# First feed-forward: new order of rows on four engines, and of the front of the next attention beside its last rows

**Trace summary.** The page is one execution under the profiler, slowest core; times in us unless marked ns, Lnnn a source line. Parts: engine busy times, 40 slices in busy tenths (PEclk is TensorE's granted clock), DMA queues, the critical chain, the costliest instruction groups (busy, mean ns, idle before and its releaser), DMA issues.

```text
span 1035.6 us, 14053 instructions
## 1 busy us (share of the span) xinstructions
PE 891.5 (86%) x4440; PEld 656.7 (63%) x4440; DVE 696.0 (67%) x1544; ACT 567.0 (55%) x1443; POOL 460.0 (44%) x398
## 2 busy tenths in 40 slices
PE   4889799998899899999779666999714999999897
PEld 2557677886788678877535454656403767676586
DVE  7784986688767777422577455888497666666554
ACT  3334455555564556566668453333256676767653
POOL 0105555464644645330067425999531545454000
PEclk9999999999999899999999776999755999999999
DMA  6101000100001000030220002000020000000000
GB/s 218 31 0 36 16 26 16 46 16 26 16 18 44 1 26 16 30 129 1 100 117 2 0 32 72 24 21 18 3 78 15 6 7 6 6 7 1 1 8 33
DMA packets 15935, 32.87 MB, mean 32 GB/s; under 512 B 5888, under 2 KB 9216, under 8 KB 14848
## 3 DMA queue, kind: packets, MB, share of 16 engines
q1 hardware_dynamic: 15872, 32.08, 9.1%
HBM read 31.03 MB, written 1.05 MB: 31 GB/s over the span
## 4 chain that ended last, share of the span: by engine, by line
PE 57%; DVE 19%; POOL 8%; ACT 7%; issue 7%; DVEq 1%; ACTq 1%; POOLq 0%; DMA 0%; SPq 0%
PE ps L1800 9%; PE ps L2143 4%; PE ps L1830 4%; POOL ish L670 4%; PE ps L1793 4%; PE ps L1815 4%; PE ps L1857 4%; PE ps L2178 3%; PE ps L2232 3%; PE ps L2151 2%; PE ps L1834 2%; PE ps L1873 2%; PE ps L2035 2%; PE ps L1844 2%; DVE df L1261 2%
## 5 line engine op out<-in xcount | busy, mean ns | idle before, releaser
L1800 PE MATMUL ps<-yhi,whi 128*128 128x512 f32 x192 | 87.9, 458 | 13.6 <-DVEq L1279 7.2
L1800 PE MATMUL ps<-yhi,wlo 128*128 128x512 f32 x192 | 76.8, 400 | 0.0
L1800 PE MATMUL ps<-ylo,whi 128*128 128x512 f32 x192 | 76.7, 399 | 0.0
L1137 ACT ACTIVATE p<-ps,negm 128x128 f32<-128x128 f32 (+1 forms) x128 | 52.9, 424 | 40.2 <-DVE negm L1690 40.2
L707 POOL TENSOR_TENSOR ish<-ish,tabs 128x512 f32<-128x512 f32 x28 | 35.6, 1271 | 87.8 <-DVE ish L1709 87.8
L541 POOL TENSOR_TENSOR rshq<-rshq,tabqs 128x512 f32<-128x512 f32 x16 | 20.5, 1281 | 116.3 <-DVE rshq L1278 116.3
L512 POOL TENSOR_TENSOR nf<-nf,nb 128x256 f32<-128x256 f32 x24 | 22.9, 954 | 106.8 <-DVE db L1235 106.8
L1690 DVE TENSOR_REDUCE negm<-ps 128x1 f32<-128x128 f32 (+1 forms) x128 | 39.7, 352 | 42.8 <-PE ps L2145 42.8
L1092 ACT ACTIVATE ps<-ps 128x384 f32<-128x384 f32 x64 | 25.6, 422 | 67.8 <-PE ps L2106 67.8
L1815 PE MATMUL ps<-wo,ot 128*128 128x256 f32 x256 | 60.7, 380 | 0.7 <-ACT ot L797 0.7
L792 ACT ACTIVATE pta<-ps 128x512 f32<-128x512 f32 x32 | 19.1, 598 | 72.2 <-PE ps L1844 72.1
(11 more groups left out here) (334 smaller groups left out, 2854.7 us busy)
## 6 DMA issues: line engine op xcount, KB each, us to landing
wst<-in_wset SPq DMA_DIRECT2D x16, 384.0 KB, 2.9
hw<-in_hw SPq DMA_DIRECT2D x1, 4608.0 KB, 14.6
ust<-in_w SPq DMA_DIRECT2D x3, 1024.0 KB, 5.0
wvst<-in_wv SPq DMA_DIRECT2D x4, 512.0 KB, 3.8
wo<-in_wo SPq DMA_DIRECT2D x8, 256.0 KB, 2.6
wtern<-in_w SPq DMA_DIRECT2D x2, 1024.0 KB, 5.8
wi<-in_wi SPq DMA_DIRECT2D x16, 128.0 KB, 2.0
kt<-in_kt SPq DMA_DIRECT2D x4, 256.0 KB, 4.6
```

The source lines that it names most:

```text
L1137: act.activation(p1[h][:, cols], score_bank[h][:, cols], ACT.Exp, bias=negm1[h][:, q:q + 1], accum_out=sums1[h][:, q:q + 1]).then_inc(a_ex ...
L1800: last = pe.matmul(out_[:, :], wt[x][:, c, mt * P:(mt + 1) * P], yt[:, c, w * HALF:(w + 1) * HALF], start=(m == 0), stop=(m == 5))
```

**Starting point.**

| | before |
|---|---|
| time, median of 3 (lowest to highest) | 1039.13 us (1037.33 to 1041.29) |
| time of the profiled execution, its span | 1037.35 us, 1035.6 us |
| PE, PEld busy | 891.5 us (86%), 656.7 us (63%) |
| DVE, ACT, POOL busy | 696.0 us (67%), 567.0 us (55%), 460.0 us (44%) |
| first feed-forward and front | from 509.7 to about 634 us of the span |
| in that stretch (124.3 us): PE, DVE, ACT, POOL busy | 87.5, 75.3, 78.0, 60.7 us |

**Reference program.**

```python
def activation_quant(x):
    scale = 127.0 / jnp.clip(jnp.max(jnp.abs(x), axis=-1, keepdims=True), EPS, None)
    return jnp.clip(jnp.round(x * scale), -128.0, 127.0) / scale
def bitlinear(x, w, b):
    xq = activation_quant(x)
    wq = weight_quant(w)
    return jnp.einsum('bsd,fd->bsf', xq, wq) + b
h = bitlinear(x, w1, b1)
h = jax.nn.gelu(h, approximate=False)
h = layernorm(h, gamma, beta)
return bitlinear(h, w2, b2)
...
qr = _rmsnorm(hidden_states @ q_a_w.T, q_a_ln_w)
ckv = hidden_states @ kv_a_w.T
c_kv, k_pe = (ckv[..., :KVR], ckv[..., KVR:])
k_pe = _rope(k_pe[:, :, None, :], cos, sin)
ik = _layernorm(hidden_states @ idx_wk_w.T, idx_kn_w, idx_kn_b)
iw = hidden_states @ idx_wproj_w.T * IH ** (-0.5)
```

**Patch.** In the feed-forward the loops of all four engines run from -4, with the up side of row i + 4 beside the long row i, and each engine's order within an iteration changes. GpSimd takes the root of row i + 1 ahead of the passes of row i, and the front's first root ahead of those of row 7. VectorE makes y right after the wait for GpSimd's passes. The latent products move with the rows. The front's first three rounds stand inside the iterations of rows 5 to 7 (before, one stood there), and its remaining rounds have a new order on TensorE, VectorE and ScalarE. No instruction is added or removed.

```diff
--- before.py
+++ after.py
@@ -336,7 +336,7 @@
 
         FIRST_SUMS = ((ps[4], ps[5]), (ps[6], ps[7]))
 
-        LATENT = {3: (0,), 4: (1,), 5: (2, 3), 6: (4, 5), 7: (6, 7)}
+        LATENT = {-1: (0,), 0: (1, 2), 1: (3, 4), 2: (5, 6), 3: (7,)}
 
         def skewed(eng, body, chain=None, k=0):
 
@@ -603,13 +603,21 @@
                 ch.step(gp.tensor_tensor(hb[t % 4][:, :], hb[t % 4][:, :], gamb[:, :], ALU.mult))
                 gp.tensor_tensor(hb[t % 4][:, :], hb[t % 4][:, :], betb[:, :], ALU.add).then_inc(e_beta, 1)
 
-            for i in range(NT + 2):
-                if 0 <= i - 1 < NT:
-                    affine(i - 1)
-                if i < NT:
-                    inverse_root(i)
-                if 0 <= i - 2 < NT:
-                    x_plus_bias(i - 2)
+            def front_root(t):
+
+                gp.wait_ge(f_bn, t + 1)
+                gp.tensor_tensor(fs[t % 4][:, 7:10], fs[t % 4][:, 4:7], half[:, 0:3], ALU.pow).then_inc(f_rstd, 1)
+
+            inverse_root(0)
+            for i in range(NT):
+                if i + 1 < NT:
+                    inverse_root(i + 1)
+                else:
+                    front_root(0)
+                if i:
+                    x_plus_bias(i - 1)
+                affine(i)
+            x_plus_bias(NT - 1)
             gp.sem_inc(phase, 1)
 
             def causal_bias(qt):
@@ -618,8 +626,8 @@
                                  pattern=[[-1, T]], channel_multiplier=1).then_inc(i_init, 1)
 
             for t in range(NT):
-                gp.wait_ge(f_bn, t + 1)
-                gp.tensor_tensor(fs[t % 4][:, 7:10], fs[t % 4][:, 4:7], half[:, 0:3], ALU.pow).then_inc(f_rstd, 1)
+                if t:
+                    front_root(t)
                 if t == 1:
                     gp.wait_ge(s_hw, 8)
                     ch.did(gp.memset(causb[:, :, :], 0.0))
@@ -1011,51 +1019,53 @@
                 act.activation(ikt[:, cols], fout[t % 2][:, 3 * P:4 * P], ACT.Copy)
                 act.drain().then_inc(f_hi2, 1)
 
-            for i in range(NT + 2):
-                if i < NT:
-                    quantise(i)
-                    diagonal(i)
-                if 0 <= i - 1 < NT:
-                    normed(i - 1)
-                if i < NT:
-                    turned_y(i)
-                if i == 0:
+            for i in range(-4, NT):
+                if i >= 0:
+                    quantise_row(i)
+                if 0 <= i + 2 < NT:
+                    normed(i + 2)
+                if i + 4 < NT:
+                    quantise(i + 4)
+                    diagonal(i + 4)
+                for h in range(2):
+                    if i >= 0:
+                        turned_row(i, h)
+                if i + 4 < NT:
+                    turned_y(i + 4)
+                if i == -4:
                     act.wait_ge(in_f, 16 * 6)
                     act.activation(wfhi[:, :, :], wfst[:, :, :], ACT.Copy).then_inc(f_w, 1)
-                if i == NT + 1:
-                    front_squares(0)
-                    front_copies(0)
-                if 0 <= i - 2 < NT:
-                    quantise_row(i - 2)
-                if i < NT:
-                    gelu(i)
-                if i == NT:
-                    front_tanh(2)
-                    front_upper(0)
-                for h in range(2):
-                    if 0 <= i - 2 < NT:
-                        turned_row(i - 2, h)
+                if i + 4 < NT:
+                    gelu(i + 4)
                 for n in LATENT.get(i, ()):
                     latent_copy(n)
-                if i == NT - 1:
+                if i == 3:
                     front_tanh(0)
                     front_tanh(1)
-                if i == NT:
-                    front_tanh(3)
-                    front_upper(1)
+                if i == 4:
+                    front_tanh(2)
+                if i >= 4:
+                    front_upper(i - 4)
+                if i >= 5:
+                    front_tanh(i - 2)
+                if i >= 6:
+                    front_copies(i - 6)
+                    front_scaled(i - 6)
+                if i >= 5:
+                    front_squares(i - 5)
             act.sem_inc(phase, 1)
-            for i in range(4, NT + 6):
-                if 1 <= i - 4 < NT:
-                    front_squares(i - 4)
-                    front_copies(i - 4)
-                if 0 <= i - 6 < NT:
-                    front_turned(i - 6)
-                if 0 <= i - 4 < NT:
-                    front_scaled(i - 4)
+            for i in range(3, NT + 3):
+                if i + 1 < NT:
+                    front_upper(i + 1)
+                if 0 <= i - 3 < NT:
+                    front_turned(i - 3)
+                if i + 3 < NT:
+                    front_tanh(i + 3)
+                if 0 <= i - 1 < NT:
+                    front_copies(i - 1)
+                    front_scaled(i - 1)
                 if i < NT:
-                    front_tanh(i)
-                if 0 <= i - 2 < NT:
-                    front_upper(i - 2)
+                    front_squares(i)
 
             def split_q(n, x):
 
@@ -1570,48 +1580,53 @@
                                                     qrhi[0:rows, n, cols].bitcast(F32), ALU.mult, ALU.subtract)
                 last.then_inc(f_lo2, 1)
 
-            first_row(0)
-            for i in range(NT + 3):
-                if i < NT:
-                    first_scale(i)
-                if 0 <= i - 2 < NT:
-                    statistics(i - 2)
-                    mean_part(i - 2)
-                if 0 <= i - 3 < NT:
-                    row_scale(i - 3)
-                if 0 <= i - 4 < NT:
-                    add_down(i - 4)
-                if i + 1 < NT:
-                    first_row(i + 1)
-                if i == NT:
+            for i in range(-4, NT):
+                if i >= 0:
+                    dve.wait_ge(e_beta, i + 1)
+                if i + 4 < NT:
+                    first_row(i + 4)
+                if i >= 0:
+                    row_scale(i)
+                if 0 <= i + 2 < NT:
+                    mean_part(i + 2)
+                if i >= 1:
+                    add_down(i - 1)
+                if i + 4 < NT:
+                    first_scale(i + 4)
+                if 0 <= i + 3 < NT:
+                    statistics(i + 3)
+                if i == 4:
                     front_y(0)
                     front_y(1)
-                if i == NT + 1:
-                    front_y(2)
-                    front_lower(0)
-                if i == NT + 2:
                     dve.wait_ge(in_f, 16 * 6)
-                    front_statistics(0)
-                    front_lower(1)
-                    front_variances(0)
+                if i >= 5:
+                    front_y(i - 3)
+                if i >= 7:
+                    front_rotary(i - 7)
+                if i >= 4:
+                    front_lower(i - 4)
+                if i >= 6:
+                    front_key(i - 6)
+                if i >= 5:
+                    front_statistics(i - 5)
+                    front_variances(i - 5)
+            add_down(NT - 1)
             dve.sem_inc(phase, 1)
-            for i in range(3, NT + 5):
+            for i in range(3, NT + 3):
+                if i + 2 < NT:
+                    front_y(i + 2)
+                if 0 <= i - 2 < NT:
+                    front_rotary(i - 2)
+                if i + 1 < NT:
+                    front_lower(i + 1)
+                if 0 <= i - 1 < NT:
+                    front_key(i - 1)
                 if i < NT:
-                    front_y(i)
+                    front_statistics(i)
                 if 0 <= i - 3 < NT:
-                    front_key(i - 3)
-                if 0 <= i - 2 < NT:
-                    front_statistics(i - 2)
-                if 0 <= i - 1 < NT:
-                    front_lower(i - 1)
-                if 0 <= i - 5 < NT:
-                    front_qr_lower(i - 5)
-                if 0 <= i - 2 < NT:
-                    front_variances(i - 2)
-                if 0 <= i - 3 < NT:
-                    front_rotary(i - 3)
-                if i == 3:
-                    add_down(NT - 1)
+                    front_qr_lower(i - 3)
+                if i < NT:
+                    front_variances(i)
             barrier(dve, 3)
             dve.sem_inc(i_acc, 6)
 
@@ -2051,30 +2066,30 @@
                     last = pe.transpose(bank[:, (2 + n) * P:(3 + n) * P], keys[:, t, n * P:(n + 1) * P], ident[:, :])
                 last.then_inc(f_t, 1)
 
-            for i in range(NT + 3):
-                if 0 <= i - 3 < NT:
-                    down_row(i - 3)
-                if i < NT:
-                    turn_y(i)
-                    up(i)
-                if i == NT + 1:
-                    front_project(0)
-                    front_turn_y(1)
+            for i in range(-4, NT):
                 for h in range(2):
-                    if 0 <= i - 2 < NT:
-                        turn_row(i - 2, h)
```

(24 more changed lines are left out.)

**Outcome.** Change in run time: +0.96%.

The kernel after takes 1049.14 us (median of 4 runs, 1048.62 to 1050.47) against 1039.36 us of the kernel before beside it: ratio 1.0096, 95% interval 1.0075 to 1.0118. It is slower by 9.8 us.

What follows compares the result with a forecast made beforehand. The prediction took a ScalarE and TensorE ring of about 10 us a turn as the bound in four iterations: +12 us, plus 7.5 for two longer front intervals, less about 7.5 given back, sum +12, so 1051 us (1037 to 1063).

Steps and rivals of the forecast that it cites:

- The ring of ScalarE and TensorE: Four feed-forward iterations with a long row and an up: about 10 us a turn, 3 us more each, +12 us.
- the row that the forecast set beside it: Mid feed-forward before the change: one row follows another every 6.99 us, from the starts of two rows' up products.
- The front's rounds between the last long rows: Last long rows: VectorE's variances hold the next row's scale, two more 10.75 us intervals, +7.5 us; about 7.5 given back.
- The interval that the forecast took as its measure: Before, a front projection between two last long rows: 10.75 us (577.90 to 588.65), 3.76 more than 6.99.
- the rounds give back as much as they cost: Two front rounds no longer behind the rows give back about 7.5 us, against +7.5 for two longer intervals.
- the gain of the new order: Front rounds behind the rows: a somewhat shorter order, with no size of its own in the forecast.
- VectorE and GpSimd out of each other's way: Feed-forward: GpSimd's root and VectorE's y no longer meet, so those two engines could run ahead; no size given.

**Why the prediction was right, and where its terms were off.**

The forecast was 1051 us (1037 to 1063), slower by 12 us; it became 1049.14, slower by 9.8.

**The ring of ScalarE and TensorE: right, and the main cause.** The forecast was that, in the four iterations that hold both a long row (one row's 1024 gelu channels on their way to the down product) and the up products of a later row, the new order closes a ring with little overlap: ScalarE's quantise, normalise and copies, then TensorE's down and only then its up, then ScalarE's gelu, then the next quantise. It put a turn at about 10 us, 3 us more than before, +12. That is what the trace after shows: 11.0, 11.3, 10.1 and 9.6 us between gelus, 42.0 where the kernel before took 31.1 (7.6, 7.7, 8.8 and 7.0), +10.9 us of the 11.3 by which the profiled span grew. ScalarE's busy time in them is 26.6 us in both kernels; its idle time went from 4.5 to 15.4 us. A turn is 10.5 us on average and not 10, and the row that the forecast set beside it, 6.99 us, was the shortest of the four before, whose average is 7.8. Both terms were too small, so their difference, 2.7 us, came out near the 3 forecast; in that there is luck.

The runs show that the rows' new order makes the loss. With the rows in the order of before and only the front's new order behind them, the four intervals took 31.1 us and the kernel 1034.72. With one front round among the last rows in place of three, the intervals stayed at 42.7 us. With only ScalarE's and TensorE's order within an iteration rearranged, the kernel took 1042.52 us, 6.6 less than the kernel after, and the time from the first gelu to that of the last row fell from 62.2 to 54.1 us (52.2 before). So most of the loss hangs on the order of these two engines.

How it divides among the steps of the ring is read from the chains of waits, and the runs show it in part only. With up put ahead of down alone the kernel took 1045.83 us, the idle time ahead of a gelu fell from between 3.0 and 4.6 us to 1.70, and the four intervals took 37.0 us; but of these 5.0 us only 1.1 came in the two intervals where the granted clock was 1.00 in both kernels. With ScalarE's and TensorE's order rearranged the four intervals still took 39.4 us, 2.6 less than after, and the other 5.6 us came back ahead of them, in the first rows. There the forecast put nothing: two long rows fewer stand there than before, and yet the three intervals took 20.2 us in place of 21.1, as a normalise stood ahead of each y's quantise and the granted clock was 0.78; rearranged, they took 14.7 us at 1.00. What holds the four intervals at 39.4 us then is not separated: on the chain of waits VectorE adds down's result ahead of the next y's scale, and in three of the four the bias part of up took 3.2 to 3.5 us in place of 1.84, at granted clocks of 0.80 to 0.84. VectorE's order was not tried by itself.

The Trainium skill says this of the engines' queues (PSUM — Partial Sum Buffer, Engine vs sequencer instructions): those of ScalarE, VectorE and GpSimd are strictly first in, first out, and TensorE's matmuls start in program order. The trace agrees: the bias part of up had its diagonal at 576.03 us and started at 577.68, when down ended.

**Part of the size is the clock.** The forecast took up at its length before, 1.84 + 0.86 us. In the four intervals the granted clock was 1.00 before and 0.92 after: of its two levels (2.4 and 1.2 GHz) it was at the upper throughout before, and after it was below that for part of the first two turns. Two turns after, from one long row's quantise to the next (us, then PE, PEld, DVE, ACT, POOL busy, granted clock, DMA):

```profile
552.80:563.50 10.70, 8.40 (x50) 5.39 (x50) 4.51 (x15) 7.06 (x14) 5.68 (x4) 0.84 0.00 1
563.50:573.10 9.60, 7.03 (x42) 3.85 (x42) 4.68 (x15) 6.41 (x13) 6.11 (x4) 1.00 0.00 1
```

The first turn's bias part took 2.48 us in place of 1.72. In the last two turns the clock was 1.00, and they still took about 9.6 us each, so the ring is there without the lower clock. If all four intervals had been like the last two (10.1 and 9.6 us), they would have taken 39.4 us, 8.3 more than before, an estimate; the other 2.6 us stand in the two with the lower clock. Why it was lower there stays open: with up put ahead of down, TensorE was as busy ahead of these intervals (12.8 of 20.3 us from the first gelu to that of row 3, beside 12.8 of 20.2), and the clock was 1.00 in all four.

**The front's rounds between the last long rows: the sum was near, its terms were not.** The forecast was that VectorE's variances for the front hold the next long row's scale, so that two more intervals between long rows grow to 10.75 us, and that the two front rounds give the same 7.5 us back behind the rows: net nothing. The chain of waits after shows one such interval, from the quantise (L965) of row 5 to that of row 6, with a front projection (L2050) and its squares (L994) on the path between:

```profile
590.24 1.16 ACT hb L965
...
595.43 1.55 PE ps L2050 x12
597.01 0.42 ACT junk L994 x2
...
597.67 0.04 DVE fs L1553
...
597.75 1.23 DVE sm L1473
...
599.19 0.17 DVE sm L1475
599.39 1.16 ACT hb L965
```

The mechanism is the one forecast (VectorE's variances, L1553, hold the next row's scale, L1473), but the two intervals were 9.15 and 9.4 us, not 10.75. The interval that the forecast took as its measure stood at a granted clock of 0.57, and its projection took 2.85 us on the chain; these two stood at 0.73 and 0.82, with 1.55 and 2.08 us. The stretch from the last row's gelu to the front's last turn took 63.7 us before and 64.9 after, +1.2 in place of 0. Three terms make it up, as differences between the traces. The front's new order behind the rows is worth -3.8 us: with it alone in the kernel before, the stretch took 59.9 us and the kernel 1034.72 us, 4.3 faster than before. With one round inside in place of three the kernel after's stretch took 61.6 us: so the two more rounds inside cost 3.3 us more than they give back. That leaves 1.7 for the rows themselves (61.6 against 59.9), of which four long rows are still to be quantised behind the last gelu, where the kernel before had two. So the step that failed is that the rounds give back as much as they cost: it was off by 3.3 us, hidden by the gain of the new order, which the forecast named but left out of the sum. In times, one round inside came to a median of 1046.54 us, but its runs spread over 7 us, and its profiled execution took 1050.36 us, with the loss in other stretches; so the 3.3 us rests on one trace alone.

**VectorE and GpSimd out of each other's way: right in effect, not in the instruction, and no gain to be seen.** The forecast was that the change takes VectorE's y and GpSimd's root out of each other's way. What y met before was GpSimd's passes for gamma and beta: it took 1.77 to 2.46 us beside them for rows 4 to 7, and 0.41 to 0.43 after, and over the whole span VectorE's busy time fell from 696.0 to 691.8 us. The root is what y meets after: it took 0.69 to 0.71 us beside y, and 0.55 without it. The gain does not show: after the change VectorE itself waits for the gelus (24.4 us ahead of the statistics in the feed-forward and front, where it was 8.7). No run has this part alone.

**What to carry to other kernels.**

When loops are skewed so that one iteration holds two stages of different rows, walk the iteration once around: write down for each engine in program order what it waits for, and add up the path that comes back to its start; that sum, and no engine's busy time, is the least period. Here that was 42.0 us for four turns, with ScalarE busy for 26.6. A stage's producer (here up) is worth trying ahead of the other row's consumer (here down) on its engine, and the slow consumer's inputs ahead of the copies on the other engine; then walk the new order again, as either run that did so met the next ring. Compare such turns at the same granted clock: of the 5.0 us that up ahead of down fetched in four turns, 3.9 stand in the two where the clock differed as well. Measure parts of a change one by one: here the front's new order alone was a gain of 4 us, and the rest of the change spent 14.

**What the runs showed of the hardware that was not expected.**

VectorE's y reads two tensors in SBUF (128 x 256, f32), and GpSimd's work reads SBUF too. In most of their meetings here the one that started second ended late, behind the end of the first. Before, on VectorE's timeline and GpSimd's (start us, us, what):

```profile
537.80 1.83 DVE L1470 SCALAR_TENSOR_TENSOR y<-sga,gtok 128x256 f32<-128x256 f32 x1
```

```profile
536.98 2.36 POOL L603 TENSOR_TENSOR hb<-hb,gamb 128x1024 f32<-128x1024 f32 x1 [0.91 <-ACT hb L951]
```

y begins within GpSimd's pass and ends at 539.63, 0.29 us behind the pass's end at 539.34, and 0.27 to 0.28 us behind it in the three other rows; alone it takes 0.42 us. After, y comes first and the root (L598) is the one that waits:

```profile
552.26 0.43 DVE L1480 SCALAR_TENSOR_TENSOR y<-sga,gtok 128x256 f32<-128x256 f32 x1
```

```profile
552.38 0.71 POOL L598 TENSOR_TENSOR sm<-sm,half 128x1 f32<-128x1 f32 x1 [4.74 <-DVE sm L1505]
```

The root takes 0.71 us beside y, where it took 0.55 without it (at 573.78 in the same kernel). The Trainium skill has the rule (SBUF — State Buffer, Who interferes with whom): a VectorE instruction with two inputs in SBUF contends with a GpSimd instruction that reads SBUF, the shared ports are an exclusive lock, and the order of issue decides who is blocked. These two traces agree with it, from either side: y lost 1.4 us when it came second, the root 0.16 us. A third does not: with ScalarE's and TensorE's order rearranged, y started at 530.99, 0.08 us behind the start of a root of 0.55 us, and took its usual 0.42 us, and the same came again at 536.93. So a short root ahead of y cost y nothing that these records show.
